# Finer steps in four places between the matmul stages of a graph network: last inverse, MLP, head products, last hop block

**Trace summary.** The page is one execution under the profiler, slowest core; times in us unless marked ns, Lnnn a source line. Parts: engine busy times, 40 slices in busy tenths (PEclk is TensorE's granted clock), DMA queues, the critical chain, the costliest instruction groups (busy, mean ns, idle before and its releaser), DMA issues.

```text
span 2412.4 us, 27995 instructions
## 1 busy us (share of the span) xinstructions
PE 2128.8 (88%) x10012; PEld 1078.4 (45%) x10012; DVE 1314.1 (54%) x1260; ACT 1893.7 (78%) x1006; POOL 80.5 (3%) x105
## 2 busy tenths in 40 slices
PE   6998877777778777779999999979999999999997
PEld 2333222222222222243333333334788888888886
DVE  6887876688778666666767676643111111111211
ACT  7999999989999999659999999634555555555553
POOL 0000000000000000000101010011000000000000
PEclk8999999999999999899999999989999999999999
DMA  7999644589985444258898989323333333333332
GB/s 266 354 346 341 251 174 176 207 289 335 324 326 209 187 179 192 78 207 339 334 342 343 339 310 340 136 87 131 118 95 94 90 92 88 91 91 96 109 113 82
DMA packets 154930, 500.45 MB, mean 207 GB/s; under 512 B 11104, under 2 KB 89312, under 8 KB 127872
## 3 DMA queue, kind: packets, MB, share of 16 engines
q1 hardware_dynamic: 144416, 451.53, 52.6%
q0 software_dynamic: 8448, 33.56, 3.9%
q10 hardware_dynamic: 2016, 14.68, 1.7%
HBM read 327.69 MB, written 172.03 MB: 207 GB/s over the span
## 4 chain that ended last, share of the span: by engine, by line
PE 46%; ACT 24%; issue 14%; DVE 12%; DMA 4%; ACTq 0%; DVEq 0%; POOL 0%; SPq 0%; POOLq 0%
PE psA L664 14%; PE psB L664 14%; ACT ring L736 11%; DVE ring L952 8%; ACT ring L713 8%; PE psA L529 6%; ACT ring L745 5%; PE psB L640 5%; PE psB L535 3%; DMA adj_scratch<-mask 2%; DMA scores_scratch<-ring 1%; PE psB L529 1%; DVE mask L1066 1%; PE psA L454 1%; DMA mask<-adj_scratch 0%
## 5 line engine op out<-in xcount | busy, mean ns | idle before, releaser
L952 DVE TENSOR_TENSOR ring<-ring,mask 128x2048 f32<-128x2048 f32 x384 | 862.6, 2288 | 349.1 <-ACT ring L713 194.9
L529 PE MATMUL psA<-ring,lhs 128*64 128x512 f32 x3072 | 706.9, 605 | 209.8 <-DVE ring L952 190.7
L736 ACT ACTIVATE ring<-f_rows,f_half 128x2048 f32<-128x2048 f32 x382 | 742.2, 1988 | 19.2 <-issue 6.0
L856 ACT ACTIVATE adjr<-adj 128x2048 fp32r<-128x2048 uint8 x192 | 368.0, 1917 | 325.5 <-PE psA L664 164.8
L529 PEld LDWEIGHTS psA<-ring,lhs 128*64 128x64 f32 x3072 | 236.0, 139 | 661.6 <-issue 585.6
L713 ACT ACTIVATE ring<-ring 128x4096 f32<-128x4096 f32 x128 | 461.0, 3602 | 0.0
L664 PE MATMUL psA<-q,adjr 128*128 128x512 f32 (+1 forms) x1536 | 350.5, 389 | 0.0
L664 PE MATMUL psB<-q,adjr 128*128 128x512 f32 (+1 forms) x1536 | 350.1, 389 | 0.0
L664 PEld LDWEIGHTS psA<-q,adjr 128*128 128x128 f32 x1536 | 288.4, 188 | 60.2 <-issue 0.5
L664 PEld LDWEIGHTS psB<-q,adjr 128*128 128x128 f32 x1536 | 288.4, 188 | 59.8
L535 PE MATMUL psB<-ring,ones 128*32 128x512 f32 x2048 | 246.2, 598 | 0.0
(11 more groups left out here) (103 smaller groups left out, 755.3 us busy)
## 6 DMA issues: line engine op xcount, KB each, us to landing
scores_scratch<-ring SPq DMA_DIRECT2D x64, 2048.0 KB, 7.6
ring<-scores_scratch SPq DMA_DIRECT2D x64, 2048.0 KB, 9.2
mask<-in_adjT SPq DMA_DIRECT2D x64, 1024.0 KB, 8.6
adj<-adj_scratch SPq DMA_DIRECT2D x192, 256.0 KB, 2.6
adj_scratch<-mask SPq DMA_DIRECT2D x64, 256.0 KB, 8.8
mask<-adj_scratch SPq DMA_DIRECT2D x64, 256.0 KB, 3.1
mask<-adj_scratch POOLq DMA_DIRECT2D x64, 256.0 KB, 8.6
f_rows<-f_scratch ACTq DMA_DIRECT2D x14, 1024.0 KB, 8.0
```

Of the source, the lines that this page charges most:

```text
L529: mm = pe.matmul(acc[D * hh:D * hh + D, at], lhs[:, t, hh * D:(hh + 1) * D], ring[:, t, hh, at], start=first, stop=last, tile_position=(0, ...
L736: act.activation(ring[:, t, hh], f1, ACT.Tanh, bias=f2_half[:, ds(j * STEPS + t, 1), 2 * q + hh], scale=0.5).then_inc(tanh_done[t], 1)
L856: act.activation(adjr[:, s].rearrange("p t x -> p (t x)"), adj8[:, s], ACT.Copy).then_inc(cast_done[s], 1)
L952: dve.tensor_tensor(ring[:, t, hh], ring[:, t, hh], m, ALU.mult).then_inc(masked[t], 1)
```

**Old kernel.**

- median of 3 runs: 2416.48 us (2414.19 to 2419.9)
- the profiled execution: 2415.06 us, span 2412.4 us
- busy share of the span: PE 88%, ACT 78%, DVE 54%, POOL 3%
- chain that ended last: PE 46%, ACT 24%, issue 14%, DVE 12%, DMA 4%
- mean granted TensorE clock: 0.98
- mask multiply, 128x2048 (L952): 2.29 us mean of one
- last matmul of the first application ends: 973.01 us in the span
- statistics of the last block end, moments begin: 990.58 us
- encoder MLP, first norm to last statistics: 992.87 to 1034.68 us
- head products, first DVE write of a chunk: 1037.21 us
- decoder MLP, first mix of a chunk: 1546.95 us, one chunk every 3.82 us
- last matmul of the hops ends: 2398.75 us

**Task.**

```python
def L0(X, adj):
    Xw = einsum('hnd,hde->hne', heads(X), W)
    sig = sigmoid(f1[:, :, None] + f2[:, None, :])     # f1, f2: Xw times V, per head
    att = masked_softmax(adj[None] * sig, adj != 0)    # both patterns are adj
    Xc = einsum('hij,hjd->hid', att, Xw)               # first application
    Xn = batchnorm(Xc)                                 # over the 4096 rows
    emb = batchnorm(elu(Xn @ enc_W.T + enc_b) + Xn)    # encoder MLP
    Y = einsum('hij,hjd->hid', att, heads(emb))        # second application
    Y = elu(einsum('hnd,hed->hne', Y, W))
    return batchnorm(elu(Y @ dec_W.T + dec_b) + Y)     # decoder MLP

def L1(x, adj):                                        # three hops
    out, p = x @ weight[0], x
    for idx in range(1, 4):
        p = adj @ p
        out = out + p @ weight[idx]
    return out

x = layernorm(x + L0(x, adj))
return layernorm(x + L1(x, adj))
```

**Patch.** Four places, and with them some semaphores that the encoder and the decoder now share.

1. The inverse of the last block of the first application goes in quarters of 256 denominators: four reciprocals on DVE, four spreads on TensorE that alternate between two PSUM banks, four copies to `inv_blk` by ScalarE instead of two by DVE. The multiplication and the statistics stay in two halves.
2. In both MLPs TensorE signals after each output half of a chunk; ScalarE takes both exponentials, signals, then both relus; DVE's first mix waits for the exponentials alone, its second for the relus.
3. The head products read from `emb_in`, four chunk buffers in place of two (`cin`), without a loop; DVE does two chunks after each half of the first mask multiply, and the second mask multiply behind all chunks.
4. The last accumulation of the last hop stands outside of the loop. Its last four steps run by pairs of row tiles: all steps of tiles 0 and 1, a signal, all steps of tiles 2 and 3, a signal. DVE sums, takes statistics and normalizes by pairs, GpSimd takes the power by pairs, SyncE stores each pair.

```diff
@@ inverse, TensorE
+            def spread_last(p):
+                done = 2 * (BLOCKS - 1)
+                pe.wait_ge(inv_ready, done + p + 1)
+                pe.wait_ge(inv_copied, done + max(0, p - 1))
+                for k in range(2):
+                    at = (p % 2) * BANK + k * BANK // 2
+                    mm = pe.matmul(spread_ps[:, at:at + BANK // 2], spread[:, k, :],
+                                   inv_den[:, p * BANK // 2:(p + 1) * BANK // 2], start=True, stop=True)
+                mm.then_inc(spread_done, 1)
...
                 if a == 0:
-                    for r in range(2):
-                        spread_inv(BLOCKS - 1, r)
+                    for p in range(4):
+                        spread_last(p)
@@ inverse, ScalarE
+            act.wait_ge(inv_stored, 16 * (BLOCKS - 1))
+            pieces = inv_blk[:].rearrange("p (r k h x) -> p r h k x", r=2, k=2, h=2)
+            for p in range(4):
+                act.wait_ge(spread_done, 2 * (BLOCKS - 1) + p + 1)
+                act.activation(pieces[:, p // 2, p % 2],
+                               spread_ps[:, p % 2 * BANK:(p % 2 + 1) * BANK].rearrange("p (k x) -> p k x", k=2),
+                               ACT.Copy).then_inc(inv_copied, 1)
@@ inverse, DVE
-            invert(0)
-            invert(1)
+            for p in range(4):
+                at = slice(p * BANK // 2, (p + 1) * BANK // 2)
+                dve.reciprocal(inv_den[:, at], inv_den[:, at]).then_inc(inv_ready, 1)
             for r in range(2):
-                keep_inv(b, r)
-                dve.wait_ge(inv_copied, 2 * b + r + 1)
+                dve.wait_ge(inv_copied, 2 * b + 2 * r + 2)
@@ MLP, TensorE
-                            mm.then_inc(s["mm"][c], 1)
+                                mm.then_inc(s["mm"][c], 1)
@@ MLP, ScalarE
-                    act.wait_ge(s["mm"][c], i + 1 + START)
-                    act.wait_ge(s["h"][c], i + START)
+                    act.wait_ge(s["h"][c], n + i + START)
                     for o in range(PAIRS):
-                        src = chunk_ps[c][:, o * BANK:(o + 1) * BANK]
-                        act.activation(cexp[:, c, o], src, ACT.Exp, bias=par[:, bias, o:o + 1])
-                        ins = act.activation(crelu[:, c, o], src, ACT.Relu, bias=par[:, bias, o:o + 1])
+                        act.wait_ge(s["mm"][c], PAIRS * n + PAIRS * i + o + 1 + START)
+                        ins = act.activation(cexp[:, c, o], chunk_ps[c][:, o * BANK:(o + 1) * BANK], ACT.Exp,
+                                             bias=par[:, bias, o:o + 1])
+                    ins.then_inc(s["exp"][c], 1)
+                    for o in range(PAIRS):
+                        ins = act.activation(crelu[:, c, o], chunk_ps[c][:, o * BANK:(o + 1) * BANK], ACT.Relu,
+                                             bias=par[:, bias, o:o + 1])
                     ins.then_inc(s["act"][c], 1)
@@ MLP, DVE
-                    dve.wait_ge(s["act"][c], i + 1 + START)
+                    dve.wait_ge(s["exp"][c], n + i + 1)
                     dve.scalar_tensor_tensor(out=cexp[:, c], in0=cexp[:, c], scalar=1.0, in1=here,
                                              op0=ALU.min, op1=ALU.add).then_inc(s["mixed"][c], 1)
-                    dve.wait_ge(s["mixed"][c], i + 1)
+                    dve.wait_ge(s["mixed"][c], n + i + 1)
+                    dve.wait_ge(s["act"][c], n + i + 1 + START)
@@ head products, TensorE
+            def emb_products(ch):
+                c = ch % 2
+                pe.wait_ge(emb_ready[ch % 4], ch // 4 + 1)
+                pe.wait_ge(chunk["emb"]["act"][c], ch // 2 + START)
                 for t in range(CT):
                     for q in range(PAIRS):
                         at = t * F + q * P
-                        mm = pe.matmul(chunk_ps[c][:, at:at + P], cin[:, c, q, t * P:(t + 1) * P], w[:, q, :],
+                        mm = pe.matmul(chunk_ps[c][:, at:at + P], emb_in[:, ch % 4, q, t * P:(t + 1) * P], wT_sb[:, q, :],
                                        start=True, stop=True)
-                mm.then_inc(done[c], 1)
+                mm.then_inc(chunk["emb"]["mm"][c], 1)
@@ head products, DVE
-            for k in range(2):
-                with dve.Fori(k * CHUNKS // 4, (k + 1) * CHUNKS // 4) as i:
-                    for c in range(2):
-                        dve.wait_ge(chunk["emb"]["mm"][c], i + START)
-                        apply_bn(cin[:, c], 2 * i + c, chunk["emb"]["cin"][c])
-
-                dve.wait_ge(mask2_in[k], 16)
-                mask_scores(1, APP, 2 * k, mask8[:, k])
+            def apply_emb(ch):
+                if ch >= 4:
+                    dve.wait_ge(chunk["emb"]["mm"][ch % 2], (ch - 4) // 2 + 1 + START)
+                apply_bn(emb_in[:, ch % 4], ch, emb_ready[ch % 4])
+
+            for ch in range(4):
+                apply_emb(ch)
+            dve.wait_ge(mask2_in[0], 16)
+            for hh in range(2):
+                mask_scores(1, APP, 0, mask8[:, 0], (hh,))
+                apply_emb(4 + 2 * hh)
+                apply_emb(5 + 2 * hh)
+            dve.wait_ge(mask2_in[1], 16)
+            mask_scores(1, APP, 2, mask8[:, 1])
@@ end, TensorE
+            def contract_by_pairs(n, ib, c, jp, s):
+                src = (q0, q1)[n % 2]
+                acc = (psA, psB)[c]
+                pe.wait_ge(cast_done[s], n * APP + ib * ITERS + c * (ITERS // 2) + jp + 1 + START)
+                for k in range(2):
+                    for m in (2 * k, 2 * k + 1):
+                        for t in range(STEPS):
+                            j = (2 * jp + s) * STEPS + t
+                            mm = pe.matmul(acc[:, m * BANK:(m + 1) * BANK], adjr[:, s, t, m * P:(m + 1) * P],
+                                           src[:, j].rearrange("p k f -> p (k f)"), start=False, stop=t == STEPS - 1)
+                    mm.then_inc(pair_summed, 1)
@@ end, DVE
+            def ending():
...
+                for k in range(2):
+                    pair = slice(2 * k, 2 * k + 2)
+                    dve.wait_ge(pair_summed, k + 1)
+                    dve.tensor_tensor(xw[:, c, pair], acc[:, pair, 1], xw[:, c, pair], ALU.add).then_inc(sum1, 1)
+                    dve.wait_ge(sum1, sums + 2 * k + 1)
+                    dve.tensor_tensor(total[:, pair], acc[:, pair, 0], xw[:, c, pair], ALU.add).then_inc(sum1, 1)
+                    dve.wait_ge(sum1, sums + 2 * k + 2)
+                    for t in (2 * k, 2 * k + 1):
+                        ins = dve.bn_stats(ln_stats[:, t], total[:, t])
...
+                    dve.tensor_scalar(ln_small[:, 0, pair], ln_mom[:, pair, 1], LN_EPS, None, ALU.add
+                                      ).then_inc(ln_var, 1)
+                for k in range(2):
+                    pair = slice(2 * k, 2 * k + 2)
+                    dve.wait_ge(ln_rstd, blocks + k + 1)
...
+                    for t in (2 * k, 2 * k + 1):
+                        ins = dve.tensor_scalar(total[:, t], total[:, t], ln_small[:, 1, t:t + 1],
+                                                ln_small[:, 2, t:t + 1], ALU.mult, ALU.add)
+                    ins.then_inc(out_ready, 1)
@@ end, SyncE
+            for k in range(2):
+                sp.wait_ge(out_ready, CHUNKS + k)
+                sp.dma_start(out_view[CHUNKS - 1, :, 2 * k:2 * k + 2], total[:, 2 * k:2 * k + 2]
+                             ).then_inc(ending_stored, 16)
+            sp.wait_ge(ending_stored, 2 * 16)
@@ end, GpSimd
-            with pool.Fori(0, CHUNKS) as b:
+            with pool.Fori(0, CHUNKS - 1) as b:
...
+            for k in range(2):
+                pair = slice(2 * k, 2 * k + 2)
+                pool.wait_ge(ln_var, CHUNKS + k)
+                pool.tensor_tensor(ln_small[:, 1, pair], ln_small[:, 0, pair], minus_half[:, pair], ALU.pow
+                                   ).then_inc(ln_rstd, 1)
```

More of the change, by code:

```diff
@@ L123, in gnn_kernel @@
     x_half = mid("x_half", [P, QUARTERS - 1, CHUNK])
+    emb_in = placer(region + 4 * (PAIRS * N + NT * F + 2 * SPAN))("emb_in", [P, 4, PAIRS, CHUNK])
     ring_at = region + 4 * (PAIRS * N + NT * F + 2 * PAIRS * SPAN)
@@ L205, in gnn_kernel @@
         chunk = {}
-        for tag, names in (("enc", ("cin", "mm", "act", "mixed", "h")), ("emb", ("cin", "mm", "act")),
-                           ("dec", ("mm", "act", "mixed", "h"))):
+        for tag, names in (("enc", ("cin", "mm", "exp", "act", "mixed", "h")), ("emb", ("mm", "act"))):
             chunk[tag] = {n: slots(f"{tag}_{n}") for n in names}
+        emb_ready = slots("emb_ready", 4)
         stats_done = sem("stats_done")
@@ L245, in gnn_kernel @@
         out_free = sem("out_free")
+        pair_summed = sem("pair_summed")
+        ending_stored = sem("ending_stored")
         reused = [contracted, adj8_out, spilled,
@@ L253, in gnn_kernel @@
         block = ctx.enter_context(nc.Block())
+        passed = {"enc": 0, "dec": CHUNKS // 2}
         xT_view = xT.rearrange("(q p) n -> p q n", p=P)
@@ L354, in store_inv @@
```

(103 more changed lines are left out.)

10 lines of the change are left out of this document (3 added, 7 removed).

**Estimate beforehand.** DVE was taken to set the pace between the two long score stages; gains of 3.9 + 1.8 + 4.8 + 4.7 = 15.2 us gave 2401.5 us, range 2396 to 2408.

**Outcome.** The kernel now needs 0.8% less time.

The changed kernel takes 2396.93 us (2396.52 to 2397.32, 4 runs), beside it the kernel before 2415.34 us (2414.16 to 2419.9, 4 runs): 18.4 us less, ratio 0.992 with a 95% interval of 0.9908 to 0.9933. The profiled executions took 2415.06 and 2397.01 us, with spans of 2412.4 and 2395.4 us: 17.0 us are gained within the span and 1.05 outside of it.

The account below looks back on a forecast made before the run.

Parts of the forecast that it names:

- Inverse, forecast 3.9: Last inverse of the first application: quarters run spreads under reciprocals and spare DVE two copies of 1.23 us; 3.9 us gained.
- The step that was mis-sized: Last inverse, in quarters: a reciprocal about 1.65 us, a spread 1.9, a ScalarE copy about 0.7; chain ends near 986.7.
- Encoder, forecast 1.8: Encoder MLP: with both exponentials first, the first under the second half's matmuls, the first mix starts about 1.8 us earlier.
- The decoder, rightly forecast to gain nothing: Decoder MLP: bound by DVE too, so the change gains nothing there.
- Head products, forecast 4.8: Head products: DVE needs 17.3 us but 22.7 pass, as two buffers make it wait for TensorE; four buffers gain 4.8.
- End, forecast 4.7: Kernel end: pairs let DVE end about 2.2 us earlier, SyncE's direct half stores save perhaps 2.5; 4.7 us.
- The way to no gain: Lower TensorE clock doubles second application's 3.68 us first steps; halved stores no sooner, 16 DVE waits cost; about 2412 us.

**Why the forecast direction held and its terms did not all.**

**The main cause.** The kernel became 18.4 us faster by the medians (2415.34 to 2396.93) and 18.05 by the two profiled executions. Of these, 16.6 us come from four stages in which a wait of DVE or of TensorE stood on the path: 4.8 us in the last inverse, 2.8 in the encoder, 3.7 in the head products and 5.3 at the end, by the two traces. What was gained between the applications reached the end in this pair of traces, since the second application took 478.45 and 478.48 us. The forecast of 2401.5 us with 15.2 us of gain had each sign right; its terms were 3.9, 1.8, 4.8 and 4.7. They were off by +0.9, +1.0, -1.1 and +0.6 us, so that misses partly cancel in the sum, and the time fell only just inside the range.

**Inverse, forecast 3.9, measured 4.8.** The step that was mis-sized took every quarter's spread at half the clock, 1.9 us, so that TensorE would fall behind the reciprocals. It does not: the first two quarters do run at half the clock, but then it rises and the last quarter's spread takes 1.13 us, so that DVE runs through, 1.22 + 6.59 + 1.16 + 1.29 + 1.21 + 1.29 = 12.8 us against 12.73 measured. The old form has both spreads on the path, so it depends on the clock: with the old inverse put back the stage took 17.55 us in one profile and 15.84 in another, where its second spread took 1.96 us and not 3.75. The quartered form took 12.72 or 12.73 us in all five profiles that have it. In the total the inverse is less sure: with the old one put back the kernel took 2401.47 us beside 2397.22 on the same chip, 4.25 by medians of five with overlapping ranges, but in the two profiled executions only 1.6, because the second application and the hops behind it were each 1.0 us shorter there. The second application is as short in two kernels with the new inverse, so the old one is not the reason.

**Encoder, forecast 1.8, measured 2.8.** The signals alone were sized rightly: with the old signals put back the first mix came 9.91 us after the first norm, with the new ones 7.98 to 8.21 in three profiles, that is 1.7 to 1.9 us. What the forecast left out is TensorE's clock. Before, the encoder ran at half the clock (granted 0.50, the level of 1.2 GHz) for its first 6.2 us or so, in the changed kernel for 3.5, and the first mix came 3.2 us earlier in all. This is no property of the signals; it goes with the inverse ahead of them. In all four profiles with the old inverse the clock stayed at half for 5.1 to 6.2 us, in the four with the quarters and no spare matmuls for 3.5 to 3.9, and the new signals with the old inverse gave 9.10 and 8.76 us. So the quartered inverse brought some 0.6 to 1.1 us of the encoder's gain as well, beside its own stage. TensorE stood idle ahead of the encoder for 7.8 to 8.2 us with the old inverse and for 7.6 to 7.7 with the new one; whether this or the work ahead of it moves the rise was not tried. The Trainium skill, page "TensorE: Matmul & The Clock Gate", section "What's actually happening", says that "the default state is throttled, and activity releases the throttle"; the granted clock of 0.50 behind the idle stretches of 7.4 us and more ahead of the encoder and of the head products agrees.

The forecast also missed a cost of the signals: eight chunks take 31.04 instead of 30.70 us, since in every other chunk the second mix starts 0.12 us behind the first and not 0.03. With the old signals the chunks took 30.70 us again, in the decoder 30.69. The mix now waits twice, which may be the reason; that wait alone was not tried. The decoder, rightly forecast to gain nothing, loses the same 0.35 us over its chunks and ends level because its first mix comes 0.4 us earlier. That it does with the old signals too, so they are not the reason, and what is stays open.

**Head products, forecast 4.8, measured 3.7.** The forecast added up DVE's work, 17.3 us (its terms make 17.2), and took DVE to set the pace. DVE did end its masks after 16.3 us, but then waited 2.42 us, for TensorE's products of 16.38 us and the copy behind them. TensorE's first chunk ran at half the clock. With eight spare matmuls ahead of the stage, so that the clock stayed at 1.00, it took 17.15 instead of 18.98 us; with eight more ahead of the encoder its first mix came 1.7 us sooner, and that kernel took 2392.43 us, ratio 0.9911 [0.9895, 0.9928] to the kernel before; beside the changed kernel's 0.992 this total is not clear of noise, the two stages are. Nor was "four buffers" the whole of it: two buffers with DVE's masks spread between the chunks took 20.45 us, so about 2.2 us came with the order on DVE and the unrolled loop, and 1.5 with the four buffers and the order that they allow.

**End, forecast 4.7, measured 5.3.** DVE's part shrank by 1.6 us, not 2.2: the second pair's power on GpSimd still starts 4.1 us behind the last matmul. The store gave 3.7, not 2.5. (The 4.8 us that the forecast read from the store's issue to the end count from the end of that issue; from its start they are 5.6.) Its route is most of that: with the last store moved from GpSimd's queue to SyncE's in the kernel before, the time from DVE's last operation to the end fell from 6.26 to 3.45 us. Data began to move 0.95 us behind DVE where it had been 2.0, and the end came 0.8 us behind the data where it had been 2.7. The Trainium skill, page "DMA: Bandwidth & Descriptors", section "Latency and other measured facts", gives about 0.6 us to the first byte for SyncE's kind of queue and about 1 us for GpSimd's; the order agrees, but in this case the larger part lay behind the data, of which that line says nothing.

**The way to no gain** that the forecast named, a lower clock at the second application, did not come: its first step took 3.68 us in both traces, and the stage kept its length.

**What stays open.** Of the 18.05 us between the profiled executions, 17.0 lie in their spans; another 1.05 lie outside (2.66 before, 1.61 after). Where the route of the last store was tried alone, the kernel before showed 1.7 to 2.9 us there and with SyncE's store 1.7 to 2.7, so the route does not explain it; what does was not tried. The first application varied by some 4 us between profiles of kernels that are alike in it (971.7 to 976.2 us), the second application and the hops by 1 us each, so a single run says little about a change of a few us. Apart from the last store's route, no part was put into the kernel before alone; the other three were taken out of the changed kernel, the head products' in part, and there their totals are within noise or near it. What each is worth is read from its stage.

**What to carry to other kernels.**

Between long stages, look for the one engine that waits, and split its input so that the producer's second half runs under its first; then check what binds next, because the saved wait often ends at another engine, here at TensorE's first chunk. In these traces the two stages that opened behind 7.4 us or more of idle TensorE started at half the clock, and spare matmuls in the gap were worth about as much as the finer signals: 1.7 and 1.8 us for the two stages, beside 1.7 to 1.9 for the signals. For a last store, compare the queues by the time from the last operation to the end of the span, not by the transfer.

**What the runs showed of the hardware that was not expected.**

- The time that TensorE stayed at half the clock behind an idle stretch differs at the same place. At the start of the encoder it was 5.1 to 6.2 us in the four profiles with the old inverse and 3.5 to 3.9 in the four with the new one, though the encoder's matmuls are the same. At the start of the head products, which are alike in the changed kernel and in those with the old inverse or the old signals, it was 3.8 to 6.1 us. Of the two spreads of the old inverse, 1.5 us apart, both ran at half the clock in two profiles (3.8 us each); in two others of the same code the second took 1.96 us.
- The second application took 478.45 to 478.48 us in five profiles and 477.43 to 477.45 in four, with the same code; nothing in between was seen.
- A store on GpSimd's queue that is the last thing in a kernel kept the span open 2.7 us behind its last data, one on SyncE's 0.8 us.
